# Last transform with one table for all phases of time, phase factors in the mixing matrices, folded halves, three buffers

### What is the reference?

```
def _stu_conv(phi, u, n):                       # n = 8192, u: (b, sl, d), sl = 3136 here cut by level
    Vf = jnp.fft.rfft(phi, n=n, axis=0)         # 16 filters
    Uf_p = jnp.fft.rfft(u, n=n, axis=1)
    Uf_m = jnp.fft.rfft(u * sgn3, n=n, axis=1)
    U_plus = jnp.fft.irfft(Vf * Uf_p, n=n)[:, :sl]
    U_minus = jnp.fft.irfft(Vf * Uf_m, n=n)[:, :sl] * sgn
out = einsum('btkd,k,kde->bte', U_plus, s, Mpp) + einsum('btkd,k,kde->bte', U_minus, s, Mpm) + short taps M_u
...
t = t + sum over 4 levels of weight[level] * out(level) on the first T/1, T/2, T/4, T/8 positions
```

### What was edited?

In the last transform the time is t = 8 n + r. The factor of frequency and r (the phase factor) moves out of the table into the mixing matrices of the stage before: there is now a mixing matrix for each of the 99 x 4 frequencies instead of one for all, and each is loaded for its chunk. What is left is a table of frequency by n, the same for all r. Frequencies are sorted into even and odd base frequency and real and imaginary part, so that the sums for n and 392 - n are the sum and the difference of two parts of 197 columns each: 2 x 4 products of 197 columns a phase in place of 7 of 392. ScalarE copies one part out of PSUM, VectorE adds for n and subtracts for 392 - n into a tile y, and after the eighth phase does the four multiply-adds on the whole image, contiguously (392, 392, 784 and 1568 columns). Three images are held in place of two, SP issues the stores too, and the loops are written out.

In the stage before, the product for each frequency is 4 products of 128 columns, the store of a chunk is two DMAs with a semaphore each, and prod_d is laid out with even and odd base frequencies in two halves.

```
+def tiles_of(anti):
+    return [(odd, odd ^ anti, g0, min(g0 + GT, (NFA + 1 - odd) // 2)) for odd in range(2) for g0 in (0, GT)]
+NH = NI // 2 + 1
+GT = 25
+NZ = 3
...
                 def store(ch, live=FC):
-                    sp.wait_ge(z_evac0, ch + 1)
-                    if live > 1:
-                        sp.wait_ge(z_evac1, ch + 1)
-                    sp.dma_start(prod_d[bass.ds(ch * FC * NQ, live * NQ)].rearrange("f q e -> q f e"), zst[:, 0:live * NQ]).then_inc(z_stored, 16)
+                    for f in range(live):
+                        sp.wait_ge(z_evac1 if f else z_evac0, ch + 1)
+                        row = (NFA + 1) // 2 * NQ * f + ch * NQ
+                        sp.dma_start(prod_d[row:row + NQ].rearrange("q p e -> p q e"), zst[:, f * NQ:(f + 1) * NQ]).then_inc(z_stored[f], 16)
...
+                def load_mix(ch, live=FC):
+                    sp.dma_start(mix[:, ch % 2, 0:live * NQ].rearrange("p i q -> p (i q)"),
+                                 cst["part_join"][:, ch * FC * NQ * C:(ch * FC + live) * NQ * C]).then_inc(mix_in[ch % 2], 16)
...
                         load(ch + 2, (z + 1) % 2)
                         store(ch - 1)
+                        load_mix(ch + 1)
...
                 def mix_parts(ch, live=FC):
+                    pe.wait_ge(mix_in[ch % 2], 16 * (ch // 2 + 1))
                     for f in range(live):
                         pe.wait_ge(y_evac, 2 * ch + f + 1)
-                        nc.tensor.matmul(ps[:, f, :], mix[:], yev[:, f, :], start=True, stop=True).then_inc(z_ready, 1)
+                        for q in range(NQ):
+                            part = slice(q * C, (q + 1) * C)
+                            last = nc.tensor.matmul(ps[:, f, part], mix[:, ch % 2, f * NQ + q, :], yev[:, f, part], start=True, stop=True)
+                        last.then_inc(z_ready, 1)
...
-        idft = sb("idft", [FT, RI, NFT, NI])
-        yin = sb("yin", [FT, 2, NFT, RI * C])
-        x2 = sb("x2", [C, 2, T])
+        idft = sb("idft", [GT * NQ, 2, 4, NH])
+        yin = sb("yin", [GT * NQ, NZ, 2, 4, RI * C])
+        x2 = sb("x2", [C, NZ, T])
+        y = sb("y", [C, 2, NI, RI])
+        odd_part = sb("odd_part", [C, 2, NH])
...
+                prod = prod_d.rearrange("(h f) (c b r) e -> h c b f (r e)", h=2, c=2, b=NIMG)
+                def load_products(b):
+                    for anti in range(2):
+                        for i, (odd, im, g0, g1) in enumerate(tiles_of(anti)):
+                            for lo, hi in ((g0, g0 + GT - 1), (g0 + GT - 1, g1)) if g1 - g0 == GT else ((g0, g0 + 12), (g0 + 12, g1)):
+                                sp.dma_start(yin[(lo - g0) * NQ:(hi - g0) * NQ, b % NZ, anti, i], prod[odd, im, b, lo * NQ:hi * NQ]).then_inc(y_in[b % NZ], 16)
...
+                load_products(0)
+                for lo, hi in ((0, 96), (96, GT * NQ)):
+                    sp.dma_start(idft[lo:hi].rearrange("p a i n -> p (a i n)"), cst["idft"][lo:hi]).then_inc(idft_in, 16)
+                load_products(1)
+                load_tokens(0)
+                load_products(2)
+                load_tokens(1)
+                load_tokens(2)
+                for b in range(NZ, NIMG):
+                    sp.wait_ge(z_ready, 8 * (b - NZ + 1))
+                    load_products(b)
+                    store(b - NZ)
+                    sp.wait_ge(stored[b % NZ], 16 * (b // NZ))
+                    load_tokens(b)
+                for b in range(NIMG - NZ, NIMG):
+                    store(b)
...
             def _(act):
+                for b in range(NIMG):
+                    for r in range(RI):
+                        n = RI * b + r
+                        act.wait_ge(z_ready, n + 1)
+                        if n >= 2:
+                            act.wait_ge(folded, 2 * n - 2)
+                        nc.scalar.activation(odd_part[:, r % 2, :], ps[:, r, 256:256 + NH], ACT.Copy).then_inc(odd_copied, 1)
...
             def _(pe):
+                for b in range(NIMG):
+                    pe.wait_ge(y_in[b % NZ], 16 * NLOAD * (b // NZ + 1))
                     for r in range(RI):
+                        if b:
+                            pe.wait_ge(folded, 16 * (b - 1) + 2 * r + 2)
+                        for anti in range(2):
+                            for i, (odd, im, g0, g1) in enumerate(tiles_of(anti)):
+                                n = (g1 - g0) * NQ
+                                last = nc.tensor.matmul(ps[:, r, 256 * anti:256 * anti + NH], yin[0:n, b % NZ, anti, i, r * C:(r + 1) * C],
+                                                        idft[0:n, anti, i, :], start=(i == 0), stop=(i == 3))
                         last.then_inc(z_ready, 1)
...
             def _(dve):
+                for b in range(NIMG):
+                    z = b % 2
+                    if b >= 2:
+                        dve.wait_ge(x3_done, 4 * (b - 1))
+                    for r in range(RI):
+                        dve.wait_ge(odd_copied, RI * b + r + 1)
+                        nc.vector.tensor_tensor(y[:, z, 0:NH, r], ps[:, r, 0:NH], odd_part[:, r % 2, :], ALU.add).then_inc(folded, 1)
+                        nc.vector.tensor_tensor(y[:, z, NI - 1:NH - 1:-1, r], ps[:, r, 1:NH - 1], odd_part[:, r % 2, 1:NH - 1],
+                                                ALU.subtract).then_inc(folded, 1)
+                    dve.wait_ge(folded, 16 * b + 16)
+                    dve.wait_ge(x2_in[b % NZ], 16 * (b // NZ + 1))
+                    flat = y[:, z].rearrange("p n r -> p (n r)")
+                    for lo, hi, i in REACH:
+                        nc.vector.scalar_tensor_tensor(x2[:, b % NZ, lo:hi], flat[:, lo:hi], prefix[:, i:i + 1], x2[:, b % NZ, lo:hi],
+                                                       ALU.mult, ALU.add).then_inc(x3_done, 1)
```

More of the change, by code:

```diff
@@ L1041, in _ @@
                 store(ch - 1)
+                load_mix(ch + 1)
                 store(ch)
+                load_mix(ch + 2, LAST)
                 store(ch + 1)
                 store(ch + 2, LAST)
-                sp.wait_ge(z_stored, 16 * NCH)
+                sp.wait_ge(z_stored[0], 16 * NCH)
+                sp.wait_ge(z_stored[1], 16 * (NCH - 1))
             @block.gpsimd
@@ new lines, in store @@
+                def store(b):
+                    sp.wait_ge(x3_done, 4 * b + 4)
+                    sp.dma_start(out_d[b], x2[:, b % NZ]).then_inc(stored[b % NZ], 16)
+                load_products(0)
[5 more added lines that the diff above has]
+                load_tokens(1)
@@ L1361, in _ @@
+                load_tokens(2)
[7 more added lines that the diff above has]
+                    store(b)
+                for z in range(NZ):
+                    sp.wait_ge(stored[z], 16 * len(range(z, NIMG, NZ)))
             @block.scalar
@@ L1370, in _ @@
             @block.tensor
             def _(pe):
-                def image(b, z, first=False):
-                    pe.wait_ge(y_in[z], 8 * NLOAD * b + (16 - 8 * z) * NLOAD)
+                pe.wait_ge(idft_in, 16 * 2)
+                for b in range(NIMG):
+                    pe.wait_ge(y_in[b % NZ], 16 * NLOAD * (b // NZ + 1))
                     for r in range(RI):
-                        if first:
-                            pe.wait_ge(idft_in[r], 16 * len(BODY))
-                        else:
-                            pe.wait_ge(x3_done, 32 * (b - 1) + 4 * r + 4)
-                        for t in range(NFT):
-                            n = FT if t < NFT - 1 else TAIL
-                            last = nc.tensor.matmul(ps[:, r, 0:NI], yin[0:n, z, t, r * C:(r + 1) * C], idft[0:n, r, t, :],
-                                                    start=(t == 0), stop=(t == NFT - 1))
-                        last.then_inc(z_ready, 1)
@@ L1385, in _ @@
-                image(0, 0, True)
-                image(1, 1)
-                with pe.Fori(1, NIMG // 2) as p:
-                    for z in range(2):
-                        image(2 * p + z, z)
+                        if b:
+                            pe.wait_ge(folded, 16 * (b - 1) + 2 * r + 2)
+                        for anti in range(2):
+                            for i, (odd, im, g0, g1) in enumerate(tiles_of(anti)):
+                                n = (g1 - g0) * NQ
+                                last = nc.tensor.matmul(ps[:, r, 256 * anti:256 * anti + NH], yin[0:n, b % NZ, anti, i, r * C:(r + 1) * C],
+                                                        idft[0:n, anti, i, :], start=(i == 0), stop=(i == 3))
```

95 lines of the change are left out of this document (29 added, 66 removed).

### Where does the old version spend its time?

The page is one execution under the profiler, slowest core; times in us unless marked ns, Lnnn a source line. Parts: engine busy times, 40 slices in busy tenths (PEclk is TensorE's granted clock), DMA queues, the critical chain, the costliest instruction groups (busy, mean ns, idle before and its releaser), DMA issues. The chain is left out here.

```text
span 3601.4 us, 153345 instructions
## 1 busy us (share of the span) xinstructions
PE 3163.0 (88%) x63114; PEld 2234.7 (62%) x63114; DVE 2284.5 (63%) x4254; ACT 1958.8 (54%) x4154; POOL 864.7 (24%) x2722
## 2 busy tenths in 40 slices
PE   6888888888888888888888657999999999995999
PEld 3655646646646546556466206888888888882555
DVE  4866866857758768668677496666666666661222
ACT  4866856847748658568577354555555555550000
POOL 3522514505405325135044010111111111110000
PEclk9999999999999999999999897999999999997999
DMA  1221221221122212212211531222222222219553
GB/s 36 46 68 49 47 79 39 46 75 41 38 80 46 63 53 47 71 46 46 78 39 40 106 76 32 56 56 69 56 62 63 56 69 56 59 48 247 165 176 107
DMA packets 202548, 245.67 MB, mean 68 GB/s; under 512 B 26757, under 2 KB 185937, under 8 KB 192435
## 3 DMA queue, kind: packets, MB, share of 16 engines
q1 hardware_dynamic: 200643, 222.41, 23.1%
q10 hardware_dynamic: 1152, 12.85, 0.9%
HBM read 105.73 MB, written 78.08 MB: 51 GB/s over the span
## 5 line engine op out<-in xcount | busy, mean ns | idle before, releaser
L569 ACT ACTIVATE shared<-ps,nmax 128x256 f32<-128x256 f32 x1568 | 615.9, 476 | 266.0 <-DVE nmax L652 266.0
L1272 DVE COPY gf<-psb 128x512 f32<-128x512 f32 x800 | 515.6, 686 | 323.1 <-PE psb L1104 315.2
L1211 ACT ACTIVATE gf<-psb 128x512 f32<-128x512 f32 x800 | 435.3, 595 | 445.5 <-PE psb L1104 445.3
L652 DVE TENSOR_REDUCE nmax<-ps 128x2 f32<-128x512 f32 x784 | 504.8, 685 | 248.4 <-PE ps L403 248.3
L326 POOL COPY ksel<-kT 128x64 f32 x1568 | 301.9, 235 | 753.1 <-DVE kT L683 654.7
L1104 PEld LDWEIGHTS psb<-vcur,ms 114*128 114x128 bf16 x12800 | 401.0, 98 | 104.3 <-issue 103.2
L1104 PE MATMUL psb<-vcur,ms 114*128 114x64 bf16 x12800 | 445.4, 193 | 6.6 <-issue 6.4
L415 PE MATMUL ps<-ident,shared 128*128 128x128 f32 x3136 | 440.7, 285 | 7.7 <-ACT probT L578 7.4
L338 POOL COPY vsel<-vtok 64x256 f32 x784 | 334.5, 452 | 438.9 <-PE ps L431 435.7
L1112 PE MATMUL psb<-gf,ux 128*32 128x128 f32 x12672 | 430.7, 276 | 6.3 <-issue 6.1
L403 PE MATMUL ps<-ksel,shared 32*128 32x256 f32 x3136 | 287.6, 433 | 168.3 <-ACT shared L569 152.9
(11 more groups left out here) (128 smaller groups left out, 3638.1 us busy)
## 6 DMA issues: line engine op xcount, KB each, us to landing
vsel<-vtok SPq DMA_DIRECT2D x784, 64.0 KB, 1.9
spectrum_scratch<-shared SPq DMA_DIRECT2D x32, 792.0 KB
xin<-spectrum_scratch SPq DMA_DIRECT2D x49, 512.0 KB, 5.2
product_scratch<-zst SPq DMA_DIRECT2D x49, 512.0 KB, 3.6
yin<-product_scratch SPq DMA_DIRECT2D x48, 448.0 KB
xs<-in_x_dram SPq DMA_DIRECT2D x8, 1568.0 KB, 6.6
x_scratch<-xs SPq DMA_DIRECT2D x8, 1568.0 KB, 6.0
x<-x_scratch SPq DMA_DIRECT2D x8, 1568.0 KB, 12.6
```

The lines of the kernel that those rows point to most:

```text
L569: nc.scalar.activation(prob[:, w % 2, hp, :], ps[:, hp, 0:TOPK * WT], ACT.Exp, bias=nmax[:, w % 2, hp:hp + 1]).then_inc(exp_done, 1)
L652: nc.vector.tensor_reduce(nmax[:, w % 2, 2 * a:2 * a + 2], ps[:, 2 * a:2 * a + 2, 0:TOPK * WT], AX.X, ALU.max, negate=True).then_inc(max_d ...
L1211: nc.scalar.activation(dst, src, ACT.Copy).then_inc(g_evac1, 1)
L1272: nc.vector.tensor_copy(dst, src).then_inc(g_evac0, 1)
```

### How fast was the old version?

| | |
|---|---|
| median of 3 runs | 3608.66 us (3598.35 to 3617.16) |
| profiled execution | 3603.17 us, span 3601.4 us |
| TensorE, VectorE, ScalarE, GpSimd busy | 88%, 63%, 54%, 24% of the span |
| last transform | 3250 to 3601.4 us |

### Faster or slower?

The kernel now needs 3.8% less time.

The changed kernel takes 3468.1 us (median of 4 runs, 3462.83 to 3469.66) against 3606.1 for the one before (median of 4, 3598.35 to 3617.16): ratio 0.9617, 95% interval 0.9601 to 0.9633, 138 us faster. The forecast was 3467. That closeness is partly luck. For the profiled execution itself the sum said 3461, and that execution took 3469.66 (span 3467.9). The last stage is 11.7 us longer than worked out, what lies ahead of it 3 us shorter, and the 5.5 us added for the median of before was not there to add: in later series of 7 to 15 runs the kernel before had medians of 3599 to 3603.

The account below looks back on a forecast made before the run. TensorE's columns were taken to bound it, after initial loading in the last transform. Start 3269 + 169.5 + 2.3 + tail 5.6 + store 5.8 + mixing 7 = 3459 span, 3461 with 1.8 outside, plus 5.5: 3467 us; range 3450 to 3478.

Parts of the forecast that it names:

- What bounds the kernel: Last transform: bound first by loading (9.8 MB of table), then by TensorE's columns; filter stage: columns streamed are on the path.
- Columns: Last transform: passes scale by columns to 0.1655 us, an image takes 21.2 us instead of 36.9, eight images 169.5.
- rival B: Last transform: weight loads show in the 197-column passes, 26 us more, 3493 us; chance 0.06.
- Start and clock: Start of last transform: first product at 3269, 17.0 us of loading after 3252; lower clock costs 2.3 us, once.
- Folding: Last transform: VectorE's folds and multiply-adds take 9.7 to 15.6 us an image, hidden below TensorE's 21.2; ScalarE's copy near 0.35.
- Tail and store: After the last product: copy, folds, multiply-adds and hand-overs 5.6 us, then the store 5.8 us.
- DMA: Last transform: turns of 24.1 us exceed TensorE's 21.2, but the third buffer's lead leaves 6 us of cover; costed at nothing.
- rival A: Last transform: DMA turns of 27 to 29 us become the bound, products(7) 14 us late, 3480 to 3490 us; chance 0.17.
- Rival C: Last transform: product reads slow because rows lie 64 KB apart instead of 32; at half rate 3562 us; chance 0.06.
- Mixing: Filter stage: 16 passes instead of 4 cost 0.14 us a chunk, 7 us in all; new table loads and store waits hidden.
- Rival D: Last transform: product reads slow further, below 103 GB/s (31 us an image), making the kernel slower than before; chance 0.02.
- the sign: Whole kernel: faster 0.96, same 0.015, slower 0.025; about 18 us can be told from no change.

Follow-up runs that it names:

- e3: Changed kernel with SP's order changed to products(b), tokens(b-1), store(b-3), so tokens load one turn later: 3458.48 us against 3601.76 before, ratio 0.9606.
- e5: Changed kernel with each product tile loaded by one DMA instead of two (100 rows, not 96 + 4): 3482.44 us against 3602.94 before, ratio 0.9654.
- e6: Changed kernel with product rows of one load 32 KB apart instead of 64, each store cut into two 64-partition DMAs: 3448.61 us against 3602.94 before, ratio 0.9578.
- e1: Kernel before with only each mixing product of 512 columns cut into four of 128: 3603.26 us against 3601.76, ratio 1.0006.
- e9: Changed kernel with only the filter stage's stores cut into DMAs of 64 partitions, layout kept: 3453.45 us against 3599.16 before, ratio 0.9598.
- e10: Changed kernel with the diffs of e6 and e3 together: 3444.32 us against 3599.16 before, ratio 0.9569.
- e12: Kernel before with its filter-stage stores cut by frequency and into halves of 64 partitions: 3587.52 us against 3599.16, ratio 0.9964.
- e7: Changed kernel with each 197-column product cut into 99 and 98, 2048 passes instead of 1024: 3724.86 us against 3602.94 before, ratio 1.0334.
- e11: Changed kernel itself, source unchanged, run again in the same series as e9: 3469.92 us against 3599.16 before, ratio 0.9634.

### Why was the prediction right, and where it was not?

*What bounds the kernel.* Right. Columns of TensorE set the last transform; taking 43% of them away (1024 passes of 197 for 896 of 392), and seven of eight tables, took 137 us off a stage of 351.

*Columns.* Right, rival B is out. Weight loads are still recorded at 195 ns, in passes of 2.684 / 16 = 0.168 us, so that record is no time on the path. Scaled by columns it had to be 0.1655; eight images are 2.2 us longer than the sum has them.

*Start and clock.* The first product came 20.7 us after the stage's start, not 19; the DMA engines were full (share 0.98) at 223 GB/s meanwhile, and why no faster is not shown. The first fall of the clock cost 3.0, not 2.3 (in e3 it cost 2.3).

*Folding.* VectorE has (33.4 + 33.0 + 32.3) / 8 = 12.3 us of an image's 21.5 (the third number is its multiply-adds), ScalarE's copy is 0.34; both hidden, as said. A fold takes 516 to 521 ns for 195 to 197 columns, near the strided end of the range (0.57), and the last four multiply-adds take 3.87 us, the contiguous value (3.9). The Trainium skill's rule on lines that an access leaves (SBUF — State Buffer, the passage on 16-byte cachelines) agrees with both. *Tail and store:* 5.2 and 5.6 us, for 5.6 and 5.8.

*DMA.* Here a step failed: "Cover of 6 us in the end, so I cost it at nothing". The mechanism that was written down, turns of more than TensorE's 21.2 us hidden by a lead, is what the chip does; the terms of it that were too small are the 12.5 us of an image's products and, by it, the first queue. Products alone come at 226 to 239 GB/s instead of 260, about 14 us. Seen from SP: it was to send tokens(3) at 3318 + 5.2 = 3323, which the later start of the stage makes 3327, and sent them at 3337.93. That is 11 us late after four loads of products, of which four times 1.5 are the rate, and most of the rest a store that took until then to land, with the DMA share at 0.24 meanwhile; the 5.2 us put down for it was the least of eight. The turns that follow add only 3 x 0.8, and products(7) land 21.1 us after a turn's start instead of 18.9. They were there at 3433.7, 179.7 us after the stage's start, not 164. TensorE wanted them at 3274.8 + 3.0 + 7 x 21.47 = 3428. So part of rival A came true, at a small price: 3.7 us of waits and 3.9 us of clock behind them. The price of the falling clock, as large as that of the waits, was named there and not in the sum. The sum for the stage is then: start 1.7, phases 2.2, first clock 0.7, waits 3.7, clock 3.9, tail and store -0.6: 11.6 of the 11.7 us that it is longer.

By the Trainium skill's rule on engines (DMA: Bandwidth & Descriptors, the section named at e5) the 4-row pieces would make the products 13.6 us. The measurement is about 14, but the profile doesn't confirm this as the cause: uneven engines lower the mean share, as e5 shows with 0.86, and the changed kernel has 1.04 while products land. Rival C's mechanism, the distance of rows, doesn't explain it either (e6). Whether the lower rate comes from the form of the new tiles (100 and 96 rows, where before had 114 and 108) or from their 16 DMAs in place of 14 was not tried.

*Mixing.* The filter stage grew by 7.1 us (1026.3 to 1033.4), as predicted, but only half of it for the reason given. e1 puts the passes at +1.5 (-1 to +5) by the time and 3.4 by the row; the 0.14 us a chunk were read from the joining step, which has another step behind it than mixing has. The gaps account for another 3.2 of the 7.1, 13.3 us before and 16.5 after, and they differ from execution to execution (10.9 to 14.4 in eight more traces with uncut stores). With next to no gaps the filter stage of e6, e9 and e10 is 5 to 7 us longer than e12's, from the first mixing step to the last frequency's, so the new mixing, loads and passes together, costs between 3 and 7 us. Hidden as said: the table's loads (DMA share 0.29 for 0.32), the spectrum load behind them, and the waits for z_stored. Not seen at all: that the uncut stores cost both kernels 12 to 17 us. The 13.3 us stood in the filter stage of before, as the difference of 1023 and 1004.8 for the greater part, and were passed over as a full engine.

*Rival D and the sign.* No load of products came near 31 us; 3.24 MB at the lowest rate of products alone, 226 GB/s, are 14 us.

Four things stay open. Why whole stores hold up the packets that bring TensorE its instructions, and halves hardly do. Whether the gains of order and stores add in full. Why products come 10% slower than before with all DMA engines busy. And why the clock never rose in e7.

### What carries over to other kernels?

Where a faster engine brings DMA close to full, as here with a share of 0.90, extra buffers only lend a lead: divide the bytes of one round by the rate in that mix (here 6.4 MB at 242 to 272 GB/s, 24 to 26 us) and compare it with the round of the engine; if it is longer, put the transfers that somebody waits for first, and add to each wait the slower clock behind it. A gain of a few us read off a stage of one execution may be the stage's own gaps: do the part alone before it is believed. A stage at 98% busy may still have 13 us in gaps "for nothing"; list them before calling it full, and look at the packets that load the engine's instructions: here they came late while large transfers were in flight.

### What did the runs show of the hardware that was not expected?

- TensorE can run out of instructions while its program is loaded: all 66 short gaps "for nothing" of four traces end 1.2 to 1.6 us after a late packet of 16 KB of instructions. With stores of 128 partitions 13.3 us (before) and 16.5 us (after) of gaps in 985 us of the filter stage, with stores of 64 partitions none and 0.5, and 11.6 and 16.5 us less time.
- The clock under narrow products: 2048 passes of 99 and 98 columns kept the granted clock at 0.50 (1.2 GHz) with TensorE always busy; in the changed kernel's stretch 3280 to 3285, 5 to 10 us after its first product, it was 0.96.
- A queue more can cost: with the store on its own queue the rate rose from 242 (e11) or 251 GB/s to 272, and the time by some 15 us.
- Unequal engines are cheaper than the rows per engine say: share 0.86, first load 3.3 us longer, a turn 1.4 us.
